# Shared FFN by pairs of token tiles with stationary weights, tokens turned by a DMA transpose, expert weights in eighths

## What was changed

The shared FFN is done for a pair of tiles at once: 128 x 128 blocks of the weights are stationary, and the 256 tokens of the pair move. The hidden values then come out already turned, in three thirds (256 + 256 + 192 hidden columns), of which the last takes gate and up columns mixed in one block, so the shared FFN has no TensorE transposes and no VectorE copies of them. The tokens are turned by two DMA transposes a pair, issued by SyncE. The accumulator of the down product gets two banks, in the slot steps too. Expert weights are loaded in eighths through three staging buffers. The pair steps are written out instead of looped, and the order of each engine's work in them is new.

Sizes, buffers and PSUM:

```diff
-QUARTERS = 4
-CHUNK = UNIT // QUARTERS
-SHARED_UNITS = 2
-SHARED_CHUNKS, EXPERT_CHUNKS = SHARED_UNITS * QUARTERS, E * QUARTERS
-NCHUNK = SHARED_CHUNKS + EXPERT_CHUNKS
+EIGHTHS = 8
+CHUNK = UNIT // EIGHTHS
+EXPERT_CHUNKS = E * EIGHTHS
+STAGES = 3
+PAIR = 2 * P
+THIRDS = 3
+FULL = FS // P
+HALF = FS - FULL * P
+BLOCK = 2 * HC * PAIR
+LAST_GATE = 2 * BLOCK
+LAST_MIX = LAST_GATE + HC * P
+LAST_UP = LAST_MIX + HC * P
+SDOWN = LAST_UP + HC * P
+SHARED = SDOWN + (FULL + 1) * H
+SHARED_CHUNKS = 8
+SCHUNK = SHARED // SHARED_CHUNKS
+SHARED_UNITS = NPAIR * THIRDS
...
-        act_h = sb("act_h", [P, 2, F], fp32)
-        act_hl = sb("act_hl", [P, 2, 2, FP], fp16)
-        act_t = sb("act_t", [P, 2, 2, FC, P], fp16)
+        act_h = sb("act_h", [P, 2, 2 * PAIR], fp32)
+        up_half = sb("up_half", [HALF, PAIR], fp32)
+        hid_t = sb("hid_t", [P, 2 * FULL + 1, PAIR], fp16)
+        after_stage = stage[:, :, :].rearrange("p c n -> p (c n)").bitcast(fp16)
+        act_hl = after_stage[:, 0:4 * FP].rearrange("p (u s n) -> p u s n", u=2, s=2)
+        act_t = after_stage[:, 4 * FP:4 * FP + 4 * FC * P].rearrange("p (u s c n) -> p u s c n", u=2, s=2, c=FC)
...
-        ht_v = ht_ps[:, 0:2 * FP].rearrange("p (s c n) -> p s c n", s=2, c=FC)
+        ht_v = sim_ps[:, 1, :].bitcast(fp16)[:, 0:2 * FP].rearrange("p (s c n) -> p s c n", s=2, c=FC)
         logits_ps = misc[:, 0:2 * E]
         ranks_ps = misc[:, 32:32 + 2 * E]
```

SyncE:

```diff
+            def turn_tokens(n):
+                for t in range(2):
+                    sp.wait_ge(tokens_low, 2 * n + t + 1)
+                    if n > 1:
+                        sp.wait_ge(up_ready, THIRDS * (n - 1))
+                        sp.wait_ge(logits_ready, n - 1)
+                    sp.dma_start_transpose(ring[:, n % 2, t, :, :, :].rearrange("p s c n -> p (s c) n"),
+                                           halves[t].rearrange("p s d -> p (s d)")).then_inc(tokens_turned[t], 16)
...
+            def step(m):
+                n = m + 1
+                if n < NPAIR - 1:
                     sp.wait_ge(tokens_low, 2 * n)
-                    sp.dma_start(x_in[:, 1 - r, :, :], x_pairs[ds(n + 1, 1)].rearrange("a p t d -> p (a t) d"))\
-                      .then_inc(x_loaded[1 - r], 16)
-                load_x1(n - 1, 0)
-                if not (isinstance(n, int) and n == 1):
-                    store_out(n - 2, 1)
-                load_x1(n - 1, 1)
-                store_x1(n)
-                store_tokens(n)
-                store_out(n - 1, 0)
+                    sp.dma_start(x_in[:, (n + 1) % 2, :, :], x_pairs[n + 1]).then_inc(x_loaded[(n + 1) % 2], 16)
+                load_x1(m, 0)
+                if m:
+                    store_out(m - 1, 1)
+                load_x1(m, 1)
```

GpSimd:

```diff
+            def third_low_half(m, k):
+                U = THIRDS * m + k
+                pool.wait_ge(hidden_high, U + 1)
+                if k < 2:
+                    pool.tensor_tensor(hid_t[:, FULL + 2 * k:FULL + 2 * k + 2, :].rearrange("p c n -> p (c n)"),
+                                       act_h[:, U % 2, :],
+                                       hid_t[:, 2 * k:2 * k + 2, :].rearrange("p c n -> p (c n)"),
+                                       ALU.subtract).then_inc(hidden_low, 1)
+                else:
+                    pool.tensor_tensor(hid_t[:, 2 * FULL - 1, :], act_h[:, U % 2, 0:PAIR], hid_t[:, FULL - 1, :],
+                                       ALU.subtract).then_inc(hidden_low, 1)
...
+            def step(m):
+                n, i = m + 1, EIGHTHS * m
+                if m == 1:
                     pool.wait_ge(cleared, 48)
-                scatter(n - 2, 0)
-                quarter_low_half(n, 0)
-                hidden_low_half(U + 1, 0)
-                scatter(n - 2, 1)
-                quarter_low_half(n, 1)
-                hidden_low_half(U + 2, 1)
+                if m:
+                    scatter(m - 1, 0)
+                eighth_low_half(i)
+                third_low_half(m, 0)
+                if m:
+                    scatter(m - 1, 1)
+                eighth_low_half(i + 1)
                 root_x1(n)
-                quarter_low_half(n, 2)
-                hidden_low_half(U + 3, 0)
-                tokens_low_half(n, r)
-                quarter_low_half(n, 3)
+                eighth_low_half(i + 2)
+                third_low_half(m, 1)
+                eighth_low_half(i + 3)
+                tokens_low_half(n)
```

ScalarE:

```diff
+            def load_eighth(i):
+                act.dma_start(stage[:, i % STAGES, :], wsrc[i]).then_inc(eighth_loaded[i % STAGES], 16)
+            def split_eighth(i):
...
+                            act.wait_ge(tokens_turned[t], 16 * NPAIR)
+                            act.wait_ge(tokens_stored[t], 16 * NPAIR)
                             act.wait_ge(x1_stored[t], 16 * NPAIR)
-                w = wr[:, ds(n - 1, 1), :, :].rearrange("p a s n -> p (a s) n")
-                high = w[:, 0, u * CHUNK:(u + 1) * CHUNK]
-                last = isinstance(n, int) and n == NPAIR
-                if not last:
-                    act.activation(stage[:, u % 2, :], stage[:, u % 2, :], ACT.Copy, scale=WSCALE)\
-                       .then_inc(quarter_scaled, 1)
-                if not (isinstance(n, int) and c in (0, EXPERT_CHUNKS - 1)):
-                    if last and u > 0:
-                        act.wait_ge(last_low_made, u)
+                high = wr[:, e, 0, u * CHUNK:(u + 1) * CHUNK]
...
+            def third_tanh(m, k):
+                U = THIRDS * m + k
+                act.wait_ge(gate_ready, U + 1)
+                if U > 1:
+                    act.wait_ge(hidden_low, U - 1)
+                    if k == 1:
+                        act.wait_ge(half_low, m)
+                if k == 2:
+                    act.activation(up_half[:, :], g_ps[HALF:P, PAIR:2 * PAIR], ACT.Copy).then_inc(half_copied, 1)
+                    act.wait_ge(half_copied, m + 1)
...
+            def step(m):
+                n, i = m + 1, EIGHTHS * m
+                split_eighth(i)
+                third_tanh(m, 0)
+                split_eighth(i + 1)
                 exp_sims(n)
-                if not (isinstance(n, int) and n == NPAIR - 1):
-                    columns(n + 1, 1 - r)
-                mlp_tanh(U + 2, 1)
-                split_quarter(n, 1)
-                mlp_high(U + 2, 1)
-                exp_router(n - 1)
-                split_quarter(n, 2)
-                mlp_act(U + 3, 0)
-                norm(n, r)
-                split_quarter(n, 3)
-            act.wait_ge(constants_made, 11)
+                third_high(m, 0)
+                exp_router(m)
```

VectorE:

```diff
+            def third_gate(m, k):
+                U = THIRDS * m + k
+                dve.wait_ge(tanh_ready, U + 1)
+                dve.scalar_tensor_tensor(act_h[:, U % 2, :], act_h[:, U % 2, :], 1.0, g_ps[:, :], ALU.add, ALU.mult)\
+                   .then_inc(gate_left, 1)
+            def third_hidden(m, k):
+                U = THIRDS * m + k
+                dve.wait_ge(gate_left, U + 1)
+                dve.wait_ge(up_ready, U + 1)
+                if k < 2:
+                    dve.scalar_tensor_tensor(act_h[:, U % 2, :], act_h[:, U % 2, :], 0.5 / WSCALE ** 2, u_ps[:, :],
+                                             ALU.mult, ALU.mult).then_inc(hidden_ready, 1)
+                else:
+                    half = act_h[0:HALF, U % 2, PAIR:2 * PAIR]
+                    tick(dve.scalar_tensor_tensor(half, half, 0.5 / WSCALE ** 2, up_half[:, :], ALU.mult, ALU.mult))
+                    dve.scalar_tensor_tensor(act_h[:, U % 2, 0:PAIR], act_h[:, U % 2, 0:PAIR], 0.5 / WSCALE ** 2,
+                                             u_ps[:, 0:PAIR], ALU.mult, ALU.mult).then_inc(hidden_ready, 1)
+            def half_low_half(m):
+                U = THIRDS * m + 2
+                dve.wait_ge(hidden_high, U + 1)
+                dve.tensor_tensor(hid_t[HALF:P, 2 * FULL, :], act_h[0:HALF, U % 2, PAIR:2 * PAIR],
...
+            def step(m):
+                n = m + 1
                 attention_logits(n)
+                third_gate(m, 0)
                 attention_top(n)
-                shared_out(n - 2, 1)
-                hidden_out(U + 1, 0)
-                route_choose(n - 1)
-                mlp_hidden(U + 2, 1)
-                attention_add(n, r)
+                if m == 0:
+                    shared_low(4)
+                route_choose(m)
+                third_hidden(m, 0)
+                if m == 0:
+                    shared_low(5)
+                attention_add(n)
+                third_gate(m, 1)
                 attention_var(n)
-                hidden_out(U + 2, 1)
-                mlp_hidden(U + 3, 0)
+                if m == 0:
+                    shared_low(6)
+                    shared_low(7)
+                route_place(m)
+                third_hidden(m, 1)
                 attention_norm(n)
-                route_place(n - 1)
-                shared_out(n - 1, 0)
+                third_gate(m, 2)
```

(145 more changed lines are left out.)

685 lines of the change are left out of this document (283 added, 402 removed).

## What the kernel has to compute

```python
x = x + tanh(g_xattn[0]) * xattn(_layernorm(x), ctx_512, W_k, b_k, ln_gamma, ln_beta)
h = _layernorm(x).reshape(-1, 512)                     # 2048 tokens
def mlp(x, wg, wu, wd):
    return silu(x @ wg.T) * (x @ wu.T) @ wd.T
scores = softmax(h @ gate_weight.T)                    # 8 experts
topk_w, topk_idx = top_k(scores, 2)                    # normalised to sum 1
y = sum over e of cw[:, e] * mlp(h, w_gate[e], w_up[e], w_down[e])   # F = 352
y = y + mlp(h, sw_gate, sw_up, sw_down)                # shared, FS = 704
x = x + tanh(g_ffn[0]) * y
```

## Baseline

| | before |
|---|---|
| three timed runs | 589.8, 586.16, 584.67 us; median 586.16 us |
| profiled execution, first to last instruction (no separate time of its own is given) | 582.0 us |
| PE busy | 504.0 us (87%), 3522 matmuls |
| DVE busy | 348.0 us (60%) |
| ACT busy | 188.1 us (32%) |
| POOL busy | 309.2 us (53%) |
| DMA | 71.14 MB, mean 122 GB/s |
| chain of waits, largest shares | DMA 38%, DVE 25%, PE 14%, issue 12% |

### Profiler output for the unedited kernel

The page is one execution under the profiler, slowest core; times in us unless marked ns, Lnnn a source line. Parts: engine busy times, 40 slices in busy tenths (PEclk is TensorE's granted clock), DMA queues, the critical chain, the costliest instruction groups (busy, mean ns, idle before and its releaser), DMA issues.

```text
span 582.0 us, 11876 instructions
## 1 busy us (share of the span) xinstructions
PE 504.0 (87%) x3522; PEld 304.7 (52%) x3523; DVE 348.0 (60%) x819; ACT 188.1 (32%) x333; POOL 309.2 (53%) x341
## 2 busy tenths in 40 slices
PE   3979788797988879897784999999999999999990
PEld 2445344454545445464442666666666666666650
DVE  2688968688586768878480444454454454454440
ACT  2565526446463555655220111111111111111110
POOL 1033665646657464676342365656556566566561
PEclk9989889899998989999997999999999999999995
DMA  7992447547454865545332155455445445445442
GB/s 261 414 339 75 134 127 149 187 58 231 95 125 163 143 190 84 189 88 189 71 93 73 40 87 94 73 80 94 78 77 90 85 75 88 89 72 89 91 73 37
DMA packets 35384, 71.14 MB, mean 122 GB/s; under 512 B 10592, under 2 KB 10848, under 8 KB 34848
## 3 DMA queue, kind: packets, MB, share of 16 engines
q0 software_dynamic: 9920, 21.01, 20.6%
q1 hardware_dynamic: 20688, 31.73, 16.7%
q10 hardware_dynamic: 4752, 18.09, 13.9%
HBM read 47.31 MB, written 23.50 MB: 122 GB/s over the span
## 4 chain that ended last, share of the span: by engine, by line
DMA 38%; DVE 25%; PE 14%; issue 12%; SPq 3%; ACT 2%; POOLq 1%; POOL 1%; another core or an unknown queue 1%; DVEq 0%; ACTq 0%
DMA out<-rows,add_rows 28%; DVE rows L1120 5%; DMA stage<-wsrc 5%; PE d_ps L1247 4%; PE g_ps L1223 3%; DMA meta<-meta_d 3%; PE u_ps L1223 2%; DVE wr L880 2%; DVE x_shift L898 2%; DMA meta_d<-slot_entry,slot_of 2%; SPq L341 2%; DVE act_t L811 1%; DVE act_h L802 1%; DVE act_h L805 1%
## 5 line engine op out<-in xcount | busy, mean ns | idle before, releaser
L811 DVE COPY act_t<-ht_ps 128x768 f16<-128x768 f16 x71 | 39.3, 554 | 101.6 <-PE ht_ps L1240 91.5
L520 POOL DMA_INDIRECT out<-rows,add_rows x39 | 62.6, 1605 | 66.0 <-DVE rows L1120 56.5
L1247 PE MATMUL d_ps<-ws,act_t 128*128 128x512 f16 x288 | 78.6, 425 | 15.9 <-DVE act_t L811 15.9
L642 ACT ACTIVATE act_hl<-act_h 128x352 f16<-128x352 f32 x71 | 35.2, 496 | 175.7 <-DVE act_h L805 175.7
L399 POOL TENSOR_TENSOR act_hl<-act_h,act_hl 128x352 f16<-128x352 f32 x71 | 62.0, 874 | 49.2 <-ACT act_hl L642 48.5
L1247 PE MATMUL d_ps<-wr,act_t 128*128 x351 | 82.1, 379 | 1.0 <-DVE act_t L811 1.0
L1223 PE MATMUL u_ps<-wr,slots_t 128*128 x468 | 82.6, 313 | 0.0
L394 POOL TENSOR_TENSOR wr<-stage,wr 128x1088 f32 (+1 forms) x28 | 63.1, 2254 | 33.2 <-ACT wr L632 33.1
L1223 PE MATMUL g_ps<-wr,slots_t 128*128 x468 | 76.2, 313 | 0.0
L637 ACT ACTIVATE act_h<-g_ps 128x352 f32<-128x352 f32 x71 | 32.5, 458 | 129.0 <-PE g_ps L1223 116.5
L1223 PE MATMUL g_ps<-ws,ring 128*128 128x352 f16 x384 | 64.5, 319 | 4.8 <-DVE act_h L805 4.8
(11 more groups left out here) (172 smaller groups left out, 673.4 us busy)
## 6 DMA issues: line engine op xcount, KB each, us to landing
stage<-wsrc ACTq DMA_DIRECT2D x32, 544.0 KB, 5.0
wr<-wsrc SPq DMA_DIRECT2D x4, 1088.0 KB, 15.5
wr<-xT SPq DMA_DIRECT2D x4, 1024.0 KB, 16.3
wr<-x SPq DMA_DIRECT2D x8, 512.0 KB, 4.8
x_d<-wr SPq DMA_DIRECT2D x16, 256.0 KB, 5.1
rows<-x_d SPq DMA_DIRECT2D x16, 256.0 KB
out<-rows SPq DMA_DIRECT2D x15, 256.0 KB, 3.6
hid_d<-wr SPq DMA_DIRECT2D x9, 256.0 KB, 4.4
```

The costliest lines, as they stand in the source:

```text
L520: pool.indirect_dma_start(out=out, out_offset=bass.IndirectOffsetOnAxis(add_rows[:, 1 - r:2 - r], 0), in_=rows[:, 1 - r, :], in_offset=Non ...
L642: act.activation(act_hl[:, p, 0, 0:F], act_h[:, p, :], ACT.Copy).then_inc(hidden_high, 1)
L811: dve.tensor_copy(act_t[:, p, :, :, :], ht_v).then_inc(hidden_left, 1)
L1247: mm = pe.matmul(d_ps[:, :], act_t[:, p, a, c, :], w[:, b, DOWN + c * H:DOWN + (c + 1) * H], start=(first and c == 0 and i == 0), stop=(la ...
```

## Expected

The prediction took TensorE, with its waits for VectorE copies, to bound the pair steps. Saving 5 us a pair over seven periods, 35 us, plus 3 us in the last pair gave 586 - 38 = 548 us, range 526 to 576 us.

## Measured

Slower: a run takes 4.0% more time than it did.

| | before | after |
|---|---|---|
| timed runs on one chip, median | 586.79 us (584.67 to 589.8) | 610.67 us (607.51 to 612.98) |
| ratio, with its 95% interval | | 1.0402 (1.0337 to 1.0468) |
| profiled execution, first to last instruction | 582.0 us | 609.6 us (its own time 611.38 us) |
| PE / DVE / ACT / POOL busy | 504.0 / 348.0 / 188.1 / 309.2 us | 500.3 / 303.8 / 202.8 / 312.5 us |
| granted clock, mean over the span | 0.963 | 0.924 |

The kernel is 4% slower. Of the page of after, two lines: the engines, and the loads of the expert weights.

The account below looks back on a forecast made before the run.

Parts of the forecast that it names:

- TensorE bounds it, but not alone: Pair steps, 32.6 us a pair: TensorE sets the time, busy 34.7 of 40 us, with idle waits for VectorE copies.
- 21.3 us of columns, 3 us less: TensorE's matmuls and transposes in a pair step: column work falls to 21.3 us a pair, 3 us less.
- The waits for the copies go too: Pair steps: TensorE's waits for VectorE copies, some 4 to 5 us a pair, vanish because hidden values come out turned.
- New waits in the order of ScalarE and of VectorE should keep some: Pair steps: new waits keep part of the possible 5 to 7 us saving, so 5 us a pair was taken.
- 3 us in the last pair: Last pair, whose end hangs on the scatter and gather of the slots: 3 us saved.
- The DMA transposes: Two 256 KB transposes a pair: if together 22 us or more, TensorE waits, kernel near 628 us; slower overall given 0.10.
- The slot steps stayed: Slot steps, taken as bound by TensorE: their time was to stay unchanged.

## Review

### Why the prediction was wrong

It forecast 548 us, 6% faster; the kernel became 4% slower. The main cause: in the pair steps VectorE, ScalarE and GpSimd, each working strictly in its written order, hold TensorE, and the new step order put router, attention and weight work ahead of what TensorE waits for. TensorE's idle time in seven pairs rose from 35.2 to 57.8 us, and the last pair grew from 31.1 to 46.3 us, where scatters were issued late and VectorE waited for their landing. With only the order of instructions changed (scatters earlier, each third ahead of router and attention work, which is called the best order below) the same form of FFN came from 1.040 to 1.0096 times the kernel before. The order thus accounts for 3 of the 4 per cent; why the new form is then no faster than the old one is open. (Figures from inside the best order, below, are of its profile without the last of these moves, in which the kernel took 1.0205 times the kernel before.)

- **"TensorE bounds it, but not alone."** This is the step that failed. The sum took what TensorE saves as what the pair saves. With matmuls of no use put into two gaps, by estimate 5 us a pair, the changed kernel took 1.0409 times the kernel before, against 1.0402 without: TensorE was not the bound. Under five different orders of the other engines' work the pair period lay between 32.2 and 34.6 us, and never came near TensorE's own work of about 25 us (175.9 / 7).
- **"21.3 us of columns, 3 us less."** Right in kind: with the clock at 0.96 as before, TensorE's busy time in seven periods was 175.9 us in the best order, against 191.9 us, that is 2.3 us a pair. In the changed kernel itself it does not show (190.1 us), because the granted clock fell to 0.88; the clock fell after waits, as in the gate product that took 4.12 instead of 2.78 us after a wait of 4.66 us. The working has a slip that changes little: with 0.3 us of fill taken off, the two rows give 0.14 and 0.20 us a matmul and 0.39 ns a column, not 0.15, 0.21 and 0.42, and the saving would have been 2.7 us.
- **"The waits for the copies go too."** They did go, 30 us in seven periods, and others came. By the code, each unit of 352 columns had the transposes and the down product of the unit before it to cover the hand-over to ScalarE and VectorE; now one gate bank and one up bank pass between thirds of 512 columns, with both down products at the end of the pair. That this hand-over costs the time was argued and not tested. What the runs show is that the next wait appears when one is removed: the tanh moved ahead of a weight split took the gate wait from 32.0 to 5.4 us and raised the hidden wait from 15.8 to 52.4; with three and more reorderings 30 to 41 us stood before the down product, and when the instruction behind that was moved, 49.3 us in five small kinds were left.
- **"New waits in the order of ScalarE and of VectorE should keep some."** Named, but mis-sized: 5 us were taken out of 5 to 7, which leaves them 0 to 2 us a pair. Measured, the idle time that was not there before is 57.8 less the 5.2 us left of the old 35.2, or 7.5 us a pair, as much as everything that was to be saved. GpSimd was not in the sum, and putting its scatters of a step together at its start alone gave back 1.2% (1.0276 times the kernel before).
- **"3 us in the last pair."** The other way, 15.2 us longer in the profiled execution, and 9.6 to 14.2 us longer in four other runs whose last pair was the same code. The scatters of the pair before went out 1.3 us after the last logits copy instead of 6.2 us before it (299.9 and 298.5; 276.1 and 282.3), and `route_place`, which numbers the slots on VectorE, waited until they had landed. With these scatters moved into their own pair's step, in the best order, the kernel went from 1.0205 to 1.0096 times the kernel before.
- **The DMA transposes**, the way to lose that was named, cost nothing that can be seen: they landed in 3.0 to 5.0 us, and with plain copies in their place (which leave the tokens unturned) the kernel took 1.0451 times the kernel before, not less.
- **The slot steps stayed**, as forecast: 264.8 us against 268.6, where the second includes the end of the last down product.

What stays open is what keeps the period at 32 us in the best order. ScalarE then waited 50.0 us in seven periods for the eighths of the weights to arrive (19.4 us in the changed kernel, 13.6 before), and VectorE was busy 29.5 us longer than in the changed kernel with the same instructions; no run separated these two, nor the hand-over of the banks, and no run went back to quarters or to the loop. Open too is the rest of the last pair, about 9 us.

### What to carry to other kernels

Before counting what a busy engine saves, ask whether it sets the period: put useless work of the size of its gaps into it. If the time stays, it has room there, and work saved in the same stretch may well not show. In kernels whose engines work in written order, follow a wait through two or three engines to the instruction that holds the queue, and expect the next wait behind it; here the largest wait of TensorE in the profile was worth nothing by itself (1.0426 without it, 1.0402 with it). Compare one profiled execution with another only after seeing how far two executions of the same code lie apart: here a stretch of 46.3 us took 40.7 us with the same code. A rewrite of one stage's loop is also a rewrite of every other engine's order, and a transfer whose landing somebody waits for has to be issued as early as it was before.

### What the runs showed of the hardware

**VectorE held by GpSimd.** In seven periods VectorE was busy 142.8 us in the changed kernel and 172.3 us in the best order, with 449 and 450 instructions. The growth lies in small instructions; four of them, with 5.1 us in the changed kernel, take 32.7 us in the best order. One of these, a tensor_tensor of 128x16, in both kernels (ns min/median/max), first the changed one:

```profile
L961 DVE TENSOR_TENSOR both<-mask x8: 174/174/177, 51.8 to 300.2; 128x16 f16<-128x16 f32 x8
```

```profile
L960 DVE TENSOR_TENSOR both<-mask x8: 176/1874/1889, 52.4 to 277.5; 128x16 f16<-128x16 f32 x8
```

And where the long one stands, in the timeline:

```profile
185.29 0.96 POOL L445 DMA_INDIRECT meta_d<-slot_entry,slot_of  x1 [0.30 <-issue]
...
185.65 1.88 DVE L960 TENSOR_TENSOR both<-mask 128x16 f16<-128x16 f32 x1
...
186.27 1.22 POOL L403 TENSOR_TENSOR wr<-stage,wr 128x544 f16<-128x544 f32 x1
```

It begins while GpSimd issues a scatter and ends with GpSimd's subtraction of 1.22 us. The Trainium skill, page "SBUF — State Buffer", section "Who interferes with whom", says that GpSimd and VectorE share a port pair that one of them holds for a whole instruction while the other fully blocks, and that a tensor_tensor with both inputs in SBUF contends with GpSimd's reads. The trace agrees, 1.88 against 0.17 us, but the subtraction covers only the last 1.26 us of it: the first 0.6 us fall into the issue of the scatter. Which of the two held VectorE there, no run tells.

**The clock follows the gaps.** With gaps of 4 to 5 us the granted clock of the seven periods was 0.88; with the gaps filled it was 0.97; both are means over stretches at the two levels of 1.2 and 2.4 GHz. The Trainium skill, page "TensorE: Matmul & The Clock Gate", section "What's actually happening", says that the clock is set by how busy the array has been; these two numbers agree. The lost clock cost no time here (1.0402 and 1.0409 times the kernel before), since it lay in front of a wait.

**Half the size, not half the time to land.** The 32 loads of 544 KB took 5.0 us from issue to landing before the change (median), the 64 loads of 272 KB 4.2 us after it. Smaller pieces thus gave ScalarE twice as many landings to wait for.

**A small scatter lands late.** The last of four scatters to DRAM that GpSimd issued for a pair started at 304.2 us, and VectorE, which waited for their landing, went on at 315.4 us, 11.3 us later. With plain copies in place of the transposes it was 9.6 us (303.8 to 313.4).
